# A recurrence in column groups of 32, written out row by row, and a first stage with its weights on another queue

**Profiler page.** How to read it: one execution, slowest core, us unless ns; L and a number is a source line. 1 busy time by engine, 2 the same in 40 slices (tenths; PEclk the granted TensorE clock), 3 DMA queues, 4 the chain that set the end, 5 groups by cost and what they waited for, 6 DMA issues and landing times.

```text
span 3958.4 us, 206367 instructions
## 1 busy us (share of the span) xinstructions
PE 3808.6 (96%) x78982; PEld 3237.6 (82%) x79048; DVE 2473.0 (62%) x10716; ACT 1445.6 (37%) x5317; POOL 1350.7 (34%) x3105
## 2 busy tenths in 40 slices
PE   5689999999999999999999999999999989999998
PEld 4578898988888888988888888988888856666665
DVE  7677777777777777777777777777777721111111
ACT  7633333333333333333333333333333312222222
POOL 5324444444444444444444444444444420000000
PEclk8899999999999999999999999999999999999999
DMA  4200000000000000000000000000000001111111
GB/s 156 60 7 12 11 11 11 11 11 11 11 11 11 11 11 11 11 11 12 15 11 11 11 11 11 11 11 11 11 11 11 7 24 48 42 48 42 48 43 53
DMA packets 218884, 88.00 MB, mean 22 GB/s; under 512 B 139952, under 2 KB 205904, under 8 KB 218704
## 3 DMA queue, kind: packets, MB, share of 16 engines
q1 hardware_dynamic: 215168, 83.91, 8.2%
q10 hardware_dynamic: 3664, 3.37, 0.3%
HBM read 53.70 MB, written 33.55 MB: 22 GB/s over the span
## 4 chain that ended last, share of the span: by engine, by line
PE 64%; DVE 17%; issue 10%; POOL 4%; DVEq 2%; ACTq 0%; ACT 0%; POOLq 0%
PE bank L856 16%; PE bank L1013 7%; PE bank L844 7%; PE bank L979 7%; DVE ACC L667 6%; PE bank L891 6%; PE bank L944 6%; PE bank L937 5%; PE bank L999 4%; POOL R L443 2%; PE bank L915 1%; PE bank L879 1%; PE bank L924 1%; DVE INP L684 1%; DVE H L635 1%
## 5 line engine op out<-in xcount | busy, mean ns | idle before, releaser
L856 PE MATMUL bank<-WHH,H 128*32 128x128 f32 x32768 | 1096.7, 274 | 41.3 <-DVE H L635 41.2
L856 PEld LDWEIGHTS bank<-WHH,H 128*32 128x32 f32 x32768 | 859.6, 110 | 141.1 <-DVE H L635 96.1
L844 PE MATMUL bank<-WIH,INP 128*32 128x128 f32 x16384 | 636.1, 273 | 1.5 <-DVE INP L684 1.5
L1013 PEld LDWEIGHTS bank<-Y,VT 128*128 128x128 f32 x2048 | 309.0, 188 | 251.3 <-ACT Y L552 250.0
L667 DVE SCALAR_TENSOR_TENSOR ACC<-bank,GR,ACC 128x128 f32<-128x128 f32 x1792 | 513.6, 334 | 0.9 <-ACT ACC L506 0.3
L844 PEld LDWEIGHTS bank<-WIH,INP 128*32 128x32 f32 x16384 | 469.2, 110 | 2.1 <-DVE INP L684 2.0
L979 PE MATMUL bank<-INP 128*128 128x384 bf16 (+1 forms) x1480 | 440.4, 348 | 3.7 <-issue 0.3
L766 DVE TENSOR_SCALAR bank<-INP,SH 128x512 f32<-128x512 f32 x66 | 49.7, 754 | 611.1 <-ACT Y L552 611.1
L1013 PE MATMUL bank<-Y,VT 128*128 128x32 f32 x2048 | 410.6, 283 | 0.0
L552 ACT ACTIVATE Y<-bank 128x32 f32<-128x32 f32 x1024 | 201.8, 197 | 523.2 <-PE bank L1013 523.2
L523 ACT ACTIVATE EX<-MX 128x1 f32<-128x1 f32 x256 | 75.6, 295 | 823.8 <-DVE MX L716 823.8
(11 more groups left out here) (155 smaller groups left out, 7276.3 us busy)
## 6 DMA issues: line engine op xcount, KB each, us to landing
CI<-in_x SPq DMA_DIRECT2D x64, 256.0 KB, 2.6
XR<-in_x SPq DMA_DIRECT2D x32, 512.0 KB, 4.6
lt_rows<-LC SPq DMA_DIRECT2D x256, 64.0 KB, 1.6
XR<-lt_rows SPq DMA_DIRECT2D x32, 512.0 KB, 3.2
out<-X SPq DMA_DIRECT2D x8, 2048.0 KB, 8.7
WHH<-in_w_hhT ACTq DMA_DIRECT2D x1, 1024.0 KB
X<-in_conv_w ACTq DMA_DIRECT2D x1, 576.0 KB
WIH<-in_w_ihT ACTq DMA_DIRECT2D x1, 512.0 KB
```

Source lines behind the costliest of these rows:

```text
L844: mm(pre[B * j:B * j + B, 0:128].rearrange("p (k i) -> p k i", k=KH), INP[:, par, k, t * B:(t + 1) * B], of_group(WIH[:, k, :], j), start= ...
L856: last = mm(bPRE[t % 2][B * j:B * j + B, 0:128].rearrange("p (k i) -> p k i", k=KH), H[:, ph, k, pt, :], of_group(WHH[:, k, :], j), start= ...
L1013: mm(bank[w // 16][:, (w % 16) * B:(w % 16 + 1) * B], VT[:, :], YS[:, (w - 1) % WW, :], start=False, stop=True, skip_group_check=True).the ...
```

**Timings so far.**

| | us |
|---|---|
| median of 3 runs | 3960.71 (3960.06 to 3966.04) |
| the profiled execution | 3960.2 |
| its span in the trace | 3958.4 |
| TensorE matmul busy | 3808.6 (96%) |
| VectorE busy | 2473.0 (62%) |
| ScalarE busy | 1445.6 (37%) |
| GpSimd busy | 1350.7 (34%) |
| chain that ended last | PE 64%, DVE 17%, issue 10%, POOL 4% |

**Task.**

```python
# layer 0, first half: channel norm, batch norm, a tanh recurrence over the 1024 places, output projection
xn  = batch_norm(ln_c(x)) * gamma + beta
inp = tanhshrink(seq(xn) @ w_in.T + b_in)
h_t = tanh(inp_t @ w_ih.T + b_ih + b_hh + h_{t-1} @ w_hh.T)      # 1024 steps, 512 wide
x   = x + (h @ w_out.T + b_out)
# layer 0, second half: token norm, 8 experts, the best 2 of each token
x   = x + moe(ln_t(tokens(x)), router_w, expert_w)
# layer 1, first half: channel norm, then a convolution along each row that takes the row above as carry
y_r = relu(conv9(ln_c(x)_r + y_{r-1}) + bias);  x = x + y
# layer 1, second half: token norm, batch norm of the projection, a sigmoid recurrence over the 1024 places
Wx  = batch_norm(ln_t(tokens(x)) @ W.T) * gamma1 + beta1
y_t = sigmoid(Wx_t + y_{t-1} @ V.T);  x = x + y                  # 1024 steps, 128 wide
```

**Modification.** It acts in two places. In the third stage the step's matmul, the input pieces and the zero fillers are each cut into four matmuls of 32 output columns, the fillers are 512 columns (256 beside an input piece) instead of 512 and 384 (384), and the 32 rows are written out instead of looped on TensorE. In the first stage the weights are issued by SP between chunks 4 and 24 instead of by ScalarE at the start; GpSimd splits the convolution weights in 24 pieces, one after each chunk from chunk 32 on, instead of whole; and the batch norm's aggregate comes ahead of the eviction of the expert weights, which go to other banks.

```diff
-        WARM, WARM_PIECE = (512, 384), (384,)
+        WARM, WARM_PIECE = 512, 256
...
+        CW_PIECE = TAPS * C // 24
...
-            with sp.Fori(1, 16) as k:
+            sp.wait_ge(eb_zero, 1)
+            todo = weights + late_weights
+            per_chunk = -(-len(todo) // 20)
+            for t in range(4, 24):
+                x_chunk(t // 4, t % 4)
+                for dst, src in todo[(t - 4) * per_chunk:(t - 3) * per_chunk]:
+                    sp.dma_start(dst, src).then_inc(w_ld, 16)
+            with sp.Fori(6, 16) as k:
...
-            def deviations(k):
+            def deviations(k, split_from=None):
...
+                    if split_from is not None:
+                        piece = t - 4 * split_from
+                        cols = bass.ds(piece * CW_PIECE, CW_PIECE)
+                        raw = XF[:, bass.ds(B * L - TAPS * C + piece * CW_PIECE, CW_PIECE)]
+                        nc.gpsimd.tensor_copy(CWH[:, cols], raw).then_inc(cwh_ready, 1)
+                        wait_first(pool, cwh_ready, piece + 1, pool_waits)
+                        nc.gpsimd.tensor_tensor(CWL[:, cols], raw, CWH[:, cols], ALU.subtract)
...
-            link(nc.gpsimd.tensor_copy(CWH[:, :], CWRAW))
-            link(nc.gpsimd.tensor_tensor(CWL[:, :], CWRAW, CWH[:, :], ALU.subtract))
-            with pool.Fori(CHUNKS // 8, CHUNKS // 4) as k:
+            with pool.Fori(CHUNKS // 8, CHUNKS // 8 + 6) as k:
+                deviations(k, split_from=CHUNKS // 8)
+            with pool.Fori(CHUNKS // 8 + 6, CHUNKS // 4) as k:
                 deviations(k)
...
-            for dst, src in weights:
-                act.dma_start(dst, src).then_inc(w_ld, 16)
-            act.wait_ge(eb_zero, 1)
-            for dst, src in late_weights:
-                act.dma_start(dst, src).then_inc(w_ld, 16)
...
-            dve.wait_ge(ewc_ps, 1)
-            link(nc.vector.tensor_copy(EWH[:, 0:512], bank[0][:, :]))
...
             dve.wait_ge(norm_done, 64)
             nc.vector.bn_aggr(MV0[:, :], STAT0[:, :, :].rearrange("p t s -> p (t s)")).then_inc(mv0_ready, 1)
+            dve.wait_ge(ewc_ps, 1)
+            link(nc.vector.tensor_copy(EWH[:, 0:512], bank[2][:, :]))
             dve.wait_ge(r0_ready, 1)
...
-            def inputs(r, h, piece):
+            def inputs(r, par, h, piece):
...
-                mm(bank[h][:, at:at + PIECE * B].rearrange("p (w b) -> p w b", b=B), FWST[:, :],
-                   src, start=False, stop=True, skip_group_check=True).then_inc(wx2_ps, 1)
+                src = XR[:, par, :].rearrange("p (b w) -> p b w", b=B)[:, :, w0:w0 + PIECE].rearrange("p b w -> p w b")
+                for m in groups:
+                    last = mm(bank[h][m, at:at + PIECE * B].rearrange("p (w b) -> p w b", b=B), FWST[:, m],
+                              src, start=False, stop=True, skip_group_check=True)
+                last.then_inc(wx2_ps, 1)
...
-                    mm(bank[w // 16][:, (w % 16) * B:(w % 16 + 1) * B], VT[:, :], YS[:, (w - 1) % WW, :],
-                       start=False, stop=True, skip_group_check=True).then_inc(pre2, 1)
+                    for m in groups:
+                        last = mm(bank[w // 16][m, (w % 16) * B:(w % 16 + 1) * B], VT[:, m], YS[:, (w - 1) % WW, :],
+                                  start=False, stop=True, skip_group_check=True)
+                    last.then_inc(pre2, 1)
...
-                        for cols in WARM_PIECE:
-                            zeros(cols)
-                    else:
-                        for cols in WARM:
-                            zeros(cols)
-
-            with pe.Fori(0, HH - 1) as r:
-                row(r, False)
-            row(HH - 1, True)
+                        inputs(r if h == 0 else r + 1, par ^ h, 1 - h, piece)
+                    for m in groups:
+                        mm(bank[6][m, 0:WARM if piece is None else WARM_PIECE], ZERO[:, m],
+                           ZERO[:, 0:WARM if piece is None else WARM_PIECE], start=True, stop=True)
+
+            for r in range(HH):
+                row(r, r % 2, last_row=(r == HH - 1))
```

More of the change, by code:

```diff
@@ L162, in metaformer @@
         bias_ready, pre_open = sem("bias_ready"), sem("pre_open")
-        bias_in = sem("bias_in")
+        bias_in, cwh_ready = sem("bias_in"), sem("cwh_ready")
         (xin_ready, z_ps, th_ready, inp_ready, pre_ready, tanh_done, h_sb, o_ps, tc_ready, t1_ps, moe_ps,
@@ L377, in _ @@
             pool.wait_ge(w_ld, W_LD)
-            link(nc.gpsimd.tensor_copy(CWH[:, :], CWRAW))
-            link(nc.gpsimd.tensor_tensor(CWL[:, :], CWRAW, CWH[:, :], ALU.subtract))
-            with pool.Fori(CHUNKS // 8, CHUNKS // 4) as k:
+            with pool.Fori(CHUNKS // 8, CHUNKS // 8 + 6) as k:
+                deviations(k, split_from=CHUNKS // 8)
+            with pool.Fori(CHUNKS // 8 + 6, CHUNKS // 4) as k:
                 deviations(k)
-            pool.wait_ge(ewc_sb, 3)
-            nc.gpsimd.memset(Y[:, :, :], 0.0).then_inc(ys_zero, 1)
             pool.wait_ge(mv0_ready, 1)
@@ L395, in _ @@
             gather(0, 0)
+            pool.wait_ge(ewc_ps, 2)
+            nc.gpsimd.memset(Y[:, :, :], 0.0).then_inc(ys_zero, 1)
             pool.wait_ge(ys_zero, 1)
@@ L622, in _ @@
             nc.vector.tensor_tensor(SH0[:, :], B0[:, :], TMP0[:, :], ALU.subtract).then_inc(sh0_ready, 1)
+            nc.vector.tensor_tensor(EWL[:, 0:512], bank[2][:, :], EWH[:, 0:512], ALU.subtract).then_inc(ewc_sb, 1)
             dve.wait_ge(zb_ps, 1)
             nc.vector.tensor_tensor(ZB[:, :], bank[7][:, 0:KI], BIN[:, :], ALU.add).then_inc(zb_ready, 1)
+            dve.wait_ge(ewc_ps, 2)
+            link(nc.vector.tensor_copy(EWH[:, 512:1024], bank[3][:, :]))
+            nc.vector.tensor_tensor(EWL[:, 512:1024], bank[3][:, :], EWH[:, 512:1024], ALU.subtract).then_inc(ewc_sb, 1)
+            dve.wait_ge(ewc_ps, 3)
+            nc.vector.tensor_copy(RWC, bank[5][:, 0:NE]).then_inc(ewc_sb, 1)
+            dve.wait_ge(ewc_ps, 4)
+            nc.vector.tensor_copy(FWT[:, :], bank[6][:, 0:C]).then_inc(ewc_sb, 1)
             dve.wait_ge(consts, 13)
@@ L816, in _ @@
             for h in range(2):
[L817 to L820, removed]
+                mm(bank[2 + h][:, :], CEN[:, :], EWRAW[:, 512 * h:512 * h + 512], start=True, stop=True
+                   ).then_inc(ewc_ps, 1)
+            mm(bank[5][:, 0:NE], CEN[:, :], RW[:, :], start=True, stop=True).then_inc(ewc_ps, 1)
+            nc.tensor.transpose(bank[6][:, 0:C], FW[:, :], IDN).then_inc(ewc_ps, 1)
+            pe.wait_ge(consts, 13)
+            none = H[:, 1, :, :, :].rearrange("p k s b -> p (k s b)")[:, 0:128]
+            for t in range(2):
+                last = mm(bPRE[t][:, 0:128], none, none, start=True, stop=True)
+            last.then_inc(pre_open, 1)
             pe.wait_ge(sh0_ready, 1)
@@ L826, in _ @@
             pe.wait_ge(zb_ready, 1)
[L827 to L831, removed]
             def slot(i, s, on, nxt):
@@ L996, in inputs @@
                 w0 = HALF * h + PIECE * piece
-                src = XR[:, bass.ds(r & 1, 1), :].rearrange("p a (b w) -> p (a b) w", b=B)[
-                    :, :, w0:w0 + PIECE].rearrange("p b w -> p w b")
-                mm(bank[h][:, at:at + PIECE * B].rearrange("p (w b) -> p w b", b=B), FWST[:, :],
-                   src, start=False, stop=True, skip_group_check=True).then_inc(wx2_ps, 1)
+                src = XR[:, par, :].rearrange("p (b w) -> p b w", b=B)[:, :, w0:w0 + PIECE].rearrange("p b w -> p w b")
[3 more added lines that the diff above has]
+                last.then_inc(wx2_ps, 1)
             pe.wait_ge(lr_ld, 16)
@@ L1006, in _, with row @@
                start=False, stop=True, skip_group_check=True).then_inc(wx2_ps, PIECES)
-            def row(r, last_row):
+            def row(r, par, last_row=False):
                 for w in range(WW):
                     pe.wait_ge(y2, WW * r + w + 1)
-                    mm(bank[w // 16][:, (w % 16) * B:(w % 16 + 1) * B], VT[:, :], YS[:, (w - 1) % WW, :],
-                       start=False, stop=True, skip_group_check=True).then_inc(pre2, 1)
+                    for m in groups:
+                        last = mm(bank[w // 16][m, (w % 16) * B:(w % 16 + 1) * B], VT[:, m], YS[:, (w - 1) % WW, :],
+                                  start=False, stop=True, skip_group_check=True)
+                    last.then_inc(pre2, 1)
                     h, v = w // HALF, w % HALF
@@ L1017, in row @@
                     if piece is not None and not (last_row and h):
-                        inputs(r if h == 0 else r + 1, 1 - h, piece)
-                        for cols in WARM_PIECE:
-                            zeros(cols)
-                    else:
-                        for cols in WARM:
-                            zeros(cols)
-            with pe.Fori(0, HH - 1) as r:
-                row(r, False)
-            row(HH - 1, True)
+                        inputs(r if h == 0 else r + 1, par ^ h, 1 - h, piece)
```

(1 more changed line is left out.)

**Outcome.** The edit saved 3.3% of the run time.

The kernel after took 3830.75 us (median of 4 runs, 3829.66 to 3836.56), beside 3963.15 us for the kernel before: a ratio of 0.9668, 95% interval 0.9656 to 0.968, or 132 us less. The spans of the two profiled executions, 3958.4 and 3828.5 us, differ by 129.9 us.

What follows compares the result with a forecast made beforehand. The last stage was taken as bound by a chain of 1024 steps of 0.70 us, each matmul waiting for the previous sigmoid. Sum: 3961 - 102 - 10 = 3849 us; predicted 3845 us, range 3785 to 3905 us.

Steps and rivals of the forecast that it cites:

- Narrow loads overlap, a step loses 0.10 us, 1024 steps 102 us: Last stage: eight narrow weight loads replace two wide ones, load phase 0.20 us against 0.30 us, saving 102 us over 1024 steps.
- The shorter fillers should not stand in the way: Last stage: fillers shrink from 896 columns to 512 beside each other and should not hinder the step; no time given.
- Writing 32 rows out should cost little: Last stage: 32 rows written out instead of looped should cost little; no size given.
- About 10 us in the first stage: First stage: earlier start, convolution weights in pieces and batch norm ahead of expert weights together give about 10 us.
- The aggregate's part: First stage: batch norm ahead of the expert weights, counted within the about 10 us without its own size.
- The smaller fillers may lose the clock: Last stage, strongest way to slower: clock not kept, step 0.84 us, time near 4094 us; chance of slower 0.08.

**Why the prediction was right in its direction and mechanism, and where its sizes were off.**

**The main cause** is the step of the last recurrence. With its matmul, its fillers (the matmuls with zeros between the steps) and its input pieces all in groups of 32 columns, the weight loads of a step take 0.16 us instead of 0.30 us, the common step falls from 0.695 to 0.585 us, and the 1023 steps from 716.2 to 610.9 us. With the last stage changed alone the kernel took 3855.57 us beside 3962.59 us, which is 107 us of the 132 us.

**"Narrow loads overlap, a step loses 0.10 us, 1024 steps 102 us"**: right. The load phase was estimated at 0.20 us and measured 0.16 us, the step lost 0.11 us. The stage gained 102.5 us, but that closeness is partly chance: 1024 times 0.11 us are 113 us, the slower steps behind the first input piece of each half row (0.76 to 0.87 us before) fell away, which gave 5 us, and seven pauses took 11.0 us back.

**"The shorter fillers should not stand in the way"**: true, for a reason that the prediction did not have. It treated the narrow loads as a gain by themselves. Beside the old fillers they were none: with the step alone in groups between the long full-width fillers the kernel took 3993.64 us, 0.8% more than before, and with the step alone at full width between grouped ones 4038.79 us. In the second of these traces the narrow fillers' loads start 0.34 us behind the wide step's, about where its matmuls end, against 0.06 us where both are narrow and 0.14 us where both are wide. So the gain came with all of the stage in one form. A step in groups between short full-width fillers was not run, so how much of the first loss is the fillers' length is open. The Trainium skill, "TensorEngine Tiling (Array Packing)", Key Properties, says that changing the tiling mode drains TensorE; the late starts of the fillers agree with it. The same section of the Trainium skill says that different tiles can load weights in parallel; eight loads of 0.11 us each, together in 0.16 us, agree.

**"Writing 32 rows out should cost little"**: it costs 11 us, in seven pauses of TensorE about 8 us behind the issue of each 2 MB store. With seven of the eight stores left out they were gone, and the steps took 598.7 us instead of 610.9 us. With the stores in place but the step at full width, which has fewer instructions, they were gone as well. The prediction gave the term no price; that a store holds up the instruction fetch fits, but is inferred. The other way costs more: a loop over pairs of rows, all else equal, took 3921.77 us, 91 us more, with two pauses at each of 14 jumps back.

**"About 10 us in the first stage"**: this is the term that was mis-sized. The first stage gave 18.6 us. By the starts of ScalarE's copies of the same chunk in the two timelines, 9.3 us come from the earlier start and 2.2 us from the convolution weights in pieces; the remaining 7.1 us come behind the last chunk. Of these, 5.4 us are the batch norm's aggregate, which no longer waits for the expert weights (it starts 0.04 us behind the last statistics instead of 5.47 us); the rest is not separated. The aggregate's part the prediction put into its sum without a price. The second stage, which the change does not touch, gave another 8.8 us, for which the prediction had nothing. With the last stage changed alone the second stage took 2982.7 us, as before, so this comes with the first stage's code. How is open: the 8.8 us are spread evenly over the stage, 0.034 us for each of its 256 groups, and no run isolates them. These two terms, 8.6 and 8.8 us more than forecast, make up most of the 18 us between the forecast's sum of 3849 us and the measured 3831 us.

**"The smaller fillers may lose the clock"**: it did not happen, the granted clock was 1.00 over the steps. The danger was real, though: with the shorter fillers at full width, and a full-width step, the granted clock fell to 0.50 (1.2 GHz) after 4 us of the steps, these took 0.92 or 0.96 us, and the kernel took 4204.64 us.

**What to carry to other kernels.**

In a chain of small matmuls that reloads its weights after each wait, look at the loads: here they took 0.30 us of a step of 0.70 us, and cut into column groups they overlapped. The step gained by it only when everything that ran between the loads on TensorE, fillers included, had the same form; so change the form of all of it together, and measure. Before a long loop body is chosen over written-out code, or the other way round, look in the trace for stops of the engine without a releaser, at the jump back and beside large stores. A filler is sized by the granted clock in the trace, and has to be looked at again whenever its form or the step's changes.

**What the runs showed of the hardware that was not expected.**

- A stage that mixes forms of 128 and of 32 columns was slower than either form alone: mean steps of 0.731 us (step narrow, fillers wide) and 0.802 us (step wide, fillers narrow), against 0.700 us with all wide and 0.597 us with all narrow. In the 0.731 us the length of the wide fillers may have a share.
- A jump back over two rows of this code stopped TensorE twice, 6.8 us a turn (95 us in 14 turns), and the looped kernel fetched more instruction bytes than the one written out, 3.13 against 2.64 MB. The Trainium skill, "Runtime: NRT & Kernel Launch", Instruction fetch mechanics, says that a taken branch to a target outside the fetched window stalls until it is fetched; the pauses at the jumps agree with it.
- The same section of the Trainium skill calls the cost of moving to the next block of straight-line code mostly hidden. Here TensorE stopped seven times for 1.4 to 2.1 us behind 2 MB stores, if these stops are fetches, as seems likely; with the stores left out it did not stop, nor with the stores and a full-width step, where the program's instructions are 1.85 instead of 2.64 MB.
